# Exchanging the partition halves of a table by DMA in place of a TensorE matmul

## The diff under test

For parts 2 to 7, two transfers from SBUF to SBUF move each partition half of the coarse table into the other half of g_b's first slot. They are issued from SyncE's queue after the store of unit U - 1, at U = 8, 16, ..., 48. Part_b then reads this slot instead of gen_ps: it fills the second slot first (k = 1) and overwrites the first one in place afterwards (k = 0), and `part_sum` follows in the same order. Parts 0 and 1 still use TensorE. The y factor stays there too, and the wait for gen_ps to be free moves from the exchange to `mode_sums`.

```diff
+            def exchange(c):
+                sp.wait_ge(g_tab, 3 * c + 1)
+                sp.wait_ge(g_sum, 2 * (c - 1))
+                for to, of in ((slice(0, N), slice(N, P)), (slice(N, P), slice(0, N))):
+                    sp.dma_start(g_b[to, c % 2, 0:HIGH * 2 * PART], osc[of, c % 2, 0:HIGH * 2 * PART]
+                                 ).then_inc(g_moved, 16)
...
+                if U % 8 == 0 and U and U // 8 + 1 < PARTS:
+                    exchange(U // 8 + 1)
...
             def part_sum(c, k):
-                pool.wait_ge(g_gb, 2 * c + k + 1)
+                pool.wait_ge(g_gb, 2 * c + 2 - k)
...
-                        part_sum(c, k)
+                        part_sum(c, 1 - k)
...
                 pe.wait_ge(g_sum, 2 * c + 2)
+                if c > 1:
+                    pe.wait_ge(g_ybc, 2 * c)
...
-                    if r == at["swap"]:
+                    if r == at["swap"] and c == 1:
                         exchange(c)
...
             def part_b(c, k):
-                dve.wait_ge(g_swap, c + 1)
-                dve.tensor_tensor(g_of(g_b, c)[:, k], swapped, factor(c, 1, k), ALU.mult).then_inc(g_gb, 1)
+                if c < 2:
+                    dve.wait_ge(g_swap, c + 1)
+                    exchanged = swapped
+                else:
+                    dve.wait_ge(g_moved, 32 * (c - 1))
+                    exchanged = g_of(g_b, c)[:, 0]
+                    if k == 0:
+                        dve.wait_ge(g_gb, 2 * c + 1)
+                dve.tensor_tensor(g_of(g_b, c)[:, k], exchanged, factor(c, 1, k), ALU.mult).then_inc(g_gb, 1)
...
-                        part_b(c, k)
+                        part_b(c, 1 - k)
```

More of the change, by code:

```diff
@@ L189, in conv_block @@
         g_swap = sem("exchanged_in_psum")
+        g_moved = sem("exchanged_in_g_b")
         g_ga = sem("g_a_ready")
```

## The program it belongs to

```python
x = x + conv(_gn(x), D, A_re0, ..., log_dt1)
# in conv, for each axis:
K = C * (exp(dtA) - 1.0) / A                       # complex, 64 modes a channel
vand = exp(dtA[:, :, None] * arange(L))
k = 2.0 * einsum('chn,hnl->chl', K, vand).real     # the row of 256 taps
# then FFT(u) * FFT(k1) x FFT(k2), and back; y + u * D
```

## Baseline

| what | value |
|---|---|
| time, median of 3 runs | 742.65 us (742.52 to 742.73) |
| profiled execution | 742.5 us, of which the span 740.5 us |
| TensorE matmul busy | 710.2 us, 96% of the span |
| GpSimd / VectorE / ScalarE busy | 630.8 / 592.0 / 531.2 us |
| chain that ended last, on TensorE | 87% |
| DMA engines, mean busy share | 69.1% (170 MB) |
| W load of 1032 KB, issue to landing | 8.3 us (median) |
| store of 1024 KB, issue to landing | 5.4 us (median) |

### One profiled run, no edit

How to read it: one execution, slowest core, us unless ns; L and a number is a source line. 1 busy time by engine, 2 the same in 40 slices (tenths; PEclk the granted TensorE clock), 3 DMA queues, 4 the chain that set the end, 5 groups by cost and what they waited for, 6 DMA issues and landing times.

```text
span 740.5 us, 17572 instructions
## 1 busy us (share of the span) xinstructions
PE 710.2 (96%) x6806; PEld 625.6 (84%) x6806; DVE 592.0 (80%) x1043; ACT 531.2 (72%) x669; POOL 630.8 (85%) x778
## 2 busy tenths in 40 slices
PE   1689999999999999999999999999999999999998
PEld 1578888888888888888888888888888888888887
DVE  8895999779977798878987799777997777875545
ACT  6888779676777778766886667777777667676651
POOL 1389999999989898999989899898989987877770
PEclk9999999999999999999999999999999999999999
DMA  8474686976777775877777767878658687655333
GB/s 310 175 217 140 225 271 222 312 249 205 260 247 256 257 227 214 271 240 251 245 246 255 237 216 245 269 241 278 208 206 279 236 276 244 224 165 165 126 133 148
DMA packets 134802, 170.14 MB, mean 230 GB/s; under 512 B 3008, under 2 KB 68800, under 8 KB 134720
## 3 DMA queue, kind: packets, MB, share of 16 engines
q1 hardware_dynamic: 134720, 169.03, 69.1%
HBM read 101.39 MB, written 67.63 MB: 228 GB/s over the span
## 4 chain that ended last, share of the span: by engine, by line
PE 87%; POOL 5%; DVE 3%; ACT 2%; issue 2%; DMA 0%; POOLq 0%; ACTq 0%
PE y_ps L758 43%; PE z_ps L739 42%; POOL t_sb L455 2%; POOL xl L445 2%; PE gen_ps L789 1%; POOL ang L402 1%; ACT u_sb L532 1%; PE gen_ps L777 1%; ACT u_sb L607 0%; PE st_ps L719 0%; POOL g_a L402 0%; PE z_ps L758 0%; ACT xh L614 0%; ACT u_sb L537 0%; DMA a_in<-in_params 0%
## 5 line engine op out<-in xcount | busy, mean ns | idle before, releaser
L739 PE MATMUL z_ps<-W,xh 128*128 128x256 f16 x2048 | 344.3, 273 | 1.4 <-POOL xl L445 1.3
L758 PE MATMUL y_ps<-W,zh 128*128 128x256 f16 x2032 | 342.9, 273 | 1.7 <-DVE zl L891 0.9
L445 POOL TENSOR_TENSOR xl<-u_sb,xh 128x1024 f16<-128x1024 f32 x128 | 274.2, 2142 | 38.4 <-ACT xh L614 38.4
L739 PE MATMUL z_ps<-W,xl 128*128 128x256 f16 x1024 | 278.5, 272 | 0.0
L758 PE MATMUL y_ps<-W,zl 128*128 128x256 f16 x1016 | 275.3, 271 | 0.0
L891 DVE SCALAR_TENSOR_TENSOR zl<-z_ps,zh 128x512 f16<-128x512 f32 x256 | 164.5, 684 | 135.9 <-ACT zh L622 135.8
L622 ACT ACTIVATE zh<-z_ps 128x1024 f16<-128x1024 f32 x128 | 130.8, 1022 | 132.8 <-PE z_ps L739 130.7
L739 PEld LDWEIGHTS z_ps<-W,xh 128*128 128x128 f16 x2048 | 198.8, 98 | 27.2 <-POOL xl L445 1.6
L758 PEld LDWEIGHTS y_ps<-W,zh 128*128 128x128 f16 x2032 | 194.8, 96 | 30.2 <-issue 1.5
L455 POOL TENSOR_SCALAR t_sb<-x_sb,t_coef 128x512 f32<-128x512 f32 x256 | 203.4, 806 | 0.0
L913 DVE SCALAR_TENSOR_TENSOR t_sb<-y_ps,y_bc,t_sb 128x512 f32<-128x512 f32 x254 | 178.4, 741 | 1.2 <-PE y_ps L758 0.7
(11 more groups left out here) (141 smaller groups left out, 348.8 us busy)
## 6 DMA issues: line engine op xcount, KB each, us to landing
x_sb<-in_x SPq DMA_DIRECT2D x64, 1024.0 KB, 6.1
out<-t_sb SPq DMA_DIRECT2D x63, 1024.0 KB, 5.4
W<-v_rows SPq DMA_DIRECT2D x31, 1032.0 KB, 8.3
W<-v_rows SPq DMA_DIRECT2D x8, 129.0 KB, 3.9
v_rows<-v SPq DMA_DIRECT2D x32, 16.0 KB
out<-t_sb SPq DMA_DIRECT2D x1, 512.0 KB, 2.7
out<-t_sb SPq DMA_DIRECT2D x2, 256.0 KB, 2.3
c_in<-in_coefs SPq DMA_DIRECT2D x1, 256.0 KB, 2.5
```

The costliest lines, as they stand in the source:

```text
L445: pool.tensor_tensor(xl[:, n % 4], u_sb[:, n % 4], xh[:, n % 4], ALU.subtract).then_inc(xl_done, 1)
L739: ins = pe.matmul(z_ps[:, n % 2, i, L * t:L * t + L], u[:, n % 4, 2 * i + s, t, :], W[:, g % 2, row + half, s:s + L], start=n_mm == 0, sto ...
L758: ins = pe.matmul(second_out(n, i, s), z[:, n % 2, 2 * i + t, s, :], W[:, w, row + half, t:t + L], start=n_mm == 0, stop=n_mm == 5)
```

## On the chip

The edit hardly moved the run time (-0.37%).

| | before | after |
|---|---|---|
| time, median of 6 runs | 742.71 us | 740.12 us (739.92 to 740.42) |
| ratio, with its 95% interval | | 0.9963 [0.995, 0.9976] |
| profiled execution, and its span | 742.5, 740.5 us | 739.92, 737.9 us |
| TensorE matmul busy | 710.2 us | 707.6 us |
| VectorE / GpSimd busy | 592.0 / 630.8 us | 598.5 / 633.7 us |

What follows compares the result with a forecast made beforehand. The prediction took TensorE to bound the kernel: six exchanges leaving its queue at 0.44 us each give 2.6 us, and 742.65 - 2.6 = 740.0 us, with the added work off that path; range 739.0 to 742.2 us.

Steps and rivals of the forecast that it cites:

- TensorE bounds the kernel, so what leaves its queue leaves the time: TensorE, busy for 96% of the span, hardly waits for xl (1.3 us) and zl (0.9 us); freed queue time shortens the kernel.
- One exchange costs 0.44 us, read from the starts of its neighbours: In part 7 passes start at 576.16 us, the next product at 576.60 us; six exchanges give 2.6 us.
- two fp32 passes: On TensorE's queue, each of the six removed exchanges was said to be two fp32 passes.
- The exchanged half arrives in time: VectorE takes the exchanged values first at 587.15 us, leaving some 17 us; a 1 MB store ahead takes 5.4 us.
- The W load moves back by about 1 us: On the DMA queue, two issues of 0.4 to 0.5 us delay W, there at about 579 us, needed at 584.52 us.
- On VectorE only sums that are wanted later are delayed: The one multiply that now also waits for the other delays only sums wanted several pairs later.

## Afterwards

### Why the prediction was right

The main cause of the measured outcome is TensorE's queue. Six fp32 exchanges left it, each of which had held it for 0.43 to 0.44 us, and nothing else on the path changed. With the exchange matmul put back alone, beside the new transfers, the kernel took 742.51 us and the gain was gone. With neither matmul nor transfer it took 739.97 us (739.92 to 740.68), which the runs do not tell from the 740.12 us (739.92 to 740.42) of the change.

- *TensorE bounds the kernel, so what leaves its queue leaves the time.* This held. Its waits for xl and zl were 1.3 and 0.9 us in all before, and they are 1.3 and 0.8 us after, all of them ahead of the first exchange that was removed. The y factor's matmul of part 7, at the same place of the queue in both kernels, starts 2.57 us earlier, and the span is 2.6 us shorter.
- *One exchange costs 0.44 us, read from the starts of its neighbours.* This held. The six exchanges each held the queue for 0.43 to 0.44 us before, and the pace from part to part is 0.43 us shorter after. The busy time of 0.59 us would have given 6 x 0.59 = 3.5 us. The Trainium skill (FP8 and Floating Point Precision, TensorE Precision Notes) says that true fp32 takes four passes through the array. An estimate from that is four times the 0.11 us by which neighbouring fp16 matmuls of 256 columns start apart here, or 0.44 us. The granted clock was 1.00 in that stretch, the upper of the two levels. The trace agrees in the time, though it shows two records for an exchange and not four; the "two fp32 passes" of the prediction are these two records.
- *The exchanged half arrives in time.* This held, with more than 10 us to spare: the two 64 KB transfers of part 7 landed at most 5.2 us after issues at 567.67 and 568.2 us, so by about 573.4 us, and the multiply takes them at 584.58 us.
- *The W load moves back by about 1 us.* This term was too small. It was taken from two issues of 0.4 to 0.5 us, but the two small transfers together held the queue for 1.86 to 2.98 us in the six parts. In part 2 of the old kernel W was issued 0.43 us after the store ahead of it, and in the new one 2.48 us after it, which is 2 us of delay. In part 7 it is 3.1 us. It cost nothing: in part 7, W was issued at 570.71 us, landed 6.1 us later, and was wanted at 581.96 us. With each transfer made twice it was issued at 571.59 us, and the kernel still took 739.95 us.
- *On VectorE only sums that are wanted later are delayed.* The outcome held, but one cost had not been seen: the twelve multiplies by the factor take 970 ns on average, where the mean was 387 ns. In parts 3 to 7 they fill idle time ahead of zl, an input of the second product: it starts at 585.85 us with the long multiply of part 7 and at 585.86 us in the kernel with neither matmul nor transfer. In part 2 the multiply took 2.55 us and zl itself came late, at 155.06 us for 153.86 us. TensorE took that zl at 158.02 us, 1.7 us after it was done, so the time did not show it; the prediction had not counted on that slack.

### What to carry to other kernels

When one engine's queue has hardly a wait, the price of an instruction in it is the distance between the starts of its neighbours with it and without it, and that price times the count is what its removal gives. The new home of the work costs nothing as long as whatever it delays still comes before the bounding engine takes it. So hold the landing and the new order of issues against the moment at which each value is first taken, and don't go by the rise in the other engines' busy time (6.5 us on VectorE here, and none of it in the time).

### What the runs showed that was not expected

**The multiply from SBUF waits beside GpSimd.** VectorE's multiply by the factor now has both of its inputs in SBUF, 256 fp32 columns of g_b and of turned. Its first run in a part took 1.30 to 2.55 us, the second 0.40 to 0.41 us. With the exchanged values in PSUM the first took 0.36 us. In part 7 it started at 584.58 us and ended at 585.88 us, 0.28 us after GpSimd's xl (583.46 + 2.14 = 585.60 us). In part 2, the longest, the records show it from 152.58 to 155.13 us, and GpSimd's xl from 152.67 to 154.80 us, so it ended 0.33 us after xl. It started 0.09 us ahead of that xl, while the GpSimd multiply before it still ran (151.98 to 152.71 us). In the other four parts it ended 0.27 to 0.32 us after xl. With the exchange matmul put back beside the transfer, the multiply of part 7 started later, at 587.25 us, and took only 0.90 us; it ended 0.29 us after xl (587.86 us). The Trainium skill (SBUF — State Buffer, Who interferes with whom) says that a VectorE instruction with two inputs in SBUF contends with a GpSimd instruction that reads SBUF, since its second input comes through the read port that they share. The trace agrees in all six parts, and the kernel that reads PSUM shows no such length. That page alone names the port; no run here isolates it.

**Two small issues hold the DMA queue longer than a large one.** A 1 MB store is issued in 0.38 us. Of the pair of 64 KB transfers the first took about 0.5 us and the second 1.34 to 2.46 us. Why is not shown by any run, and the cause stays open.
